# Feed-forward of the last stage: scaling h, adding the rows and the small steps of the normalisation move to GpSimd, the copy of y to ScalarE

## The edit

GpSimd scales h (without the factor -1, so the subtraction in the rounding is turned round), adds the rows to y, and makes variance and shift. ScalarE copies y out of PSUM into a new tile, `y_kept`, and TensorE waits for this copy in place of the addition. `hover` and `mv` lie in SBUF and no longer in PSUM. ScalarE waits for all transposes of a slot before it copies the first.

```diff
@@ -2079,7 +2079,8 @@
         ha, hm, hq, hscale = g.ffn["ha"], g.ffn["hm"], g.ffn["hq"], g.ffn["hscale"]
         tanh, h, pre = g.ffn["tanh4"], g.ffn["h4"], g.ffn["pre4"]
         hqT = sb("hqT", [P, NKF, P])
-        stats = sb("stats4", [P, 6])
+        stats, mv = sb("stats4", [P, 6]), sb("mv4", [P, 2])
+        y_kept, hover = sb("y_kept", [P, DM]), sb("hover", [P, FF // QB])
         vare, rstd, pause = sb("vare4", [P, 1]), sb("rstd4", [P, 2]), sb("pause4", [P, 1])
         shift = sb("shift4", [P, 2])
 
@@ -2111,9 +2112,8 @@
         own_ps = bank("own4_ps")
         cut = DM + DM // QB + FF // QB
         xa = own_ps[:, 0:DM]
-        xover, hover = own_ps[:, DM:DM + DM // QB], own_ps[:, DM + DM // QB:cut]
+        xover = own_ps[:, DM:DM + DM // QB]
         largest = own_ps[:, cut:cut + FF // QB]
-        mv = own_ps[:, cut + FF // QB:cut + FF // QB + 2]
 
         scored, scores_in = sem("scored"), sem("scores_in")
         found, removed = [sem("found0"), sem("found1")], [sem("removed0"), sem("removed1")]
@@ -2123,13 +2123,14 @@
         stats_done, mv_done = sem("stats_done3"), sem("mv_done3")
         ln3_step, shift3_done, attended = sem("ln_step3"), sem("shift_done3"), sem("attended")
         w_turned, w_kept = sem("w_turned"), sem("w_kept")
-        x_step, h_step, pool_step, ln_step = sem("x_step"), sem("h_step"), sem("pool_step4"), sem("ln_step4")
+        x_step, h_step, pool_step, stats4_done = sem("x_step"), sem("h_step"), sem("pool_step4"), sem("stats_done4")
         x_scaled, xq_done, x_turned, xT_done = sem("x_scaled"), sem("xq_done"), sem("x_turned"), sem("xT_done")
         gate_full, up_full, tanh_done, h_done = sem("gate4_full"), sem("up4_full"), sem("tanh4_done"), sem("h_done")
         silu_done = sem("silu_done")
         x_size, h_size = sem("x_size"), sem("h_size")
-        h_scaled, hq_done, h_turned, hT_done = sem("h_scaled"), sem("hq_done"), sem("h_turned"), sem("hT_done")
-        y_full, y_added, var_ready, rstd_done = sem("y4_full"), sem("y_added"), sem("var_ready4"), sem("rstd_done4")
+        h_scaled, hq_done, hT_done = sem("h_scaled"), sem("hq_done"), sem("hT_done")
+        y_full, y_added, y_taken = sem("y4_full"), sem("y_added"), sem("y_taken")
+        mv4_done, spread_step = sem("mv_done4"), sem("spread_step4")
         shift_done, finished, stored = sem("shift_done4"), sem("finished4"), sem("stored4")
 
         def by_block(a):
@@ -2257,14 +2258,15 @@
                     op.then_inc(xq_done if part == 6 else x_step, 1)
 
                 def scale_h(t, part):
+
                     if part == 0:
                         dve.wait_ge(h_done, t * 2 + 2)
                         if t:
                             dve.wait_ge(hq_done, t)
                     else:
                         dve.wait_ge(h_step, t * 3 + part)
-                    op = scaled(part, h[:, :], ha[:, :], hscale[:, :], hover, FF)
-                    op.then_inc(h_scaled if part == 3 else h_step, 1)
+                    op = scaled(part, h[:, :], None, hscale[:, :], hover, FF)
+                    op.then_inc(h_step, 1)
 
                 def silu_gate(t, a):
                     dve.wait_ge(tanh_done, t * 2 + a + 1)
@@ -2275,35 +2277,21 @@
                 def times_up(t, a):
                     dve.wait_ge(up_full, t * 2 + a + 1)
                     dve.wait_ge(silu_done, t * 2 + a + 1)
+                    if t:
+                        dve.wait_ge(h_scaled, t)
                     nc.vector.scalar_tensor_tensor(out=h[:, a * HALF:(a + 1) * HALF], in0=tanh[:, a, :], scalar=0.5,
                                                    in1=up_ps[:, 0:HALF], op0=ALU.mult,
                                                    op1=ALU.mult).then_inc(h_done, 1)
 
                 def finish(t, s, part):
-
                     if part == 0:
-                        dve.wait_ge(y_full, t + 1)
-                        if t >= 2:
-                            dve.wait_ge(finished, t - 1)
-                        nc.vector.tensor_tensor(pre[:, s, :], y_ps, g.rows[:, t, :],
-                                                ALU.add).then_inc(y_added, 1)
+                        dve.wait_ge(y_added, t + 1)
+                        nc.vector.bn_stats(stats[:, :], pre[:, s, :]).then_inc(stats4_done, 1)
                     elif part == 1:
-                        dve.wait_ge(y_added, t + 1)
-                        nc.vector.bn_stats(stats[:, :], pre[:, s, :]).then_inc(ln_step, 1)
-                    elif part == 2:
-                        dve.wait_ge(ln_step, t * 2 + 1)
-
-                        nc.vector.memset(pause[:, :], 0.0)
-                        nc.vector.bn_aggr(mv, stats[:, :]).then_inc(ln_step, 1)
-                    elif part == 3:
-                        dve.wait_ge(ln_step, t * 2 + 2)
-                        nc.vector.tensor_scalar(vare[:, :], mv[:, 1:2], LN_EPS, None,
-                                                ALU.add).then_inc(var_ready, 1)
-
-                def centre(t, s):
-                    dve.wait_ge(rstd_done, t + 1)
-                    nc.vector.scalar_tensor_tensor(out=shift[:, s:s + 1], in0=mv[:, 0:1], scalar=-1.0,
-                                                   in1=rstd[:, s:s + 1], op0=ALU.mult, op1=ALU.mult).then_inc(shift_done, 1)
+                        dve.wait_ge(stats4_done, t + 1)
+                        if t:
+                            dve.wait_ge(shift_done, t)
+                        nc.vector.bn_aggr(mv[:, :], stats[:, :]).then_inc(mv4_done, 1)
 
                 def one(t, e, attends, feeds):
                     x, y, s = e + 1, e - 2, (e - 2) % 2
@@ -2313,8 +2301,6 @@
                         total_of(t - 2, 2)
                     if attends(0):
                         search(t, 0)
-                    if feeds(2):
-                        finish(y, s, 0)
                     if attends(1):
                         remove(t - 1, 2)
                     if attends(3):
@@ -2328,7 +2314,7 @@
                     if feeds(-1):
                         round_x(x, 0)
                     if feeds(2):
-                        finish(y, s, 1)
+                        finish(y, s, 0)
                     if feeds(-1):
                         round_x(x, 1)
                     if attends(3):
@@ -2336,11 +2322,9 @@
                     if feeds(-1):
                         round_x(x, 2)
                     if feeds(2):
-                        finish(y, s, 2)
+                        finish(y, s, 1)
                     if feeds(-1):
                         round_x(x, 3)
-                    if feeds(2):
-                        finish(y, s, 3)
                     if attends(1):
                         search(t - 1, 3)
                     if feeds(0):
@@ -2363,15 +2347,11 @@
                         scale_h(e, 2)
                     if attends(0):
                         search(t, 1)
-                    if feeds(0):
-                        scale_h(e, 3)
                     if attends(1):
                         remove(t - 1, 3)
                         total_of(t - 1, 1)
                     if attends(0):
                         remove(t, 1)
-                    if feeds(2):
-                        centre(y, s)
 
                 slots(one)
 
@@ -2400,12 +2380,32 @@
                     nc.gpsimd.tensor_tensor(left[:, t % 3, :], left[:, t % 3, :], scores[:, t % 3, :],
                                             ALU.mult).then_inc(selected, 1)
 
-                def spread(t):
-                    pool.wait_ge(var_ready, t + 1)
+                def add_y(t):
+                    pool.wait_ge(y_taken, t + 1)
                     if t >= 2:
                         pool.wait_ge(finished, t - 1)
-                    nc.gpsimd.tensor_tensor(rstd[:, t % 2:t % 2 + 1], vare[:, :], g.neg_half[:, 0:1],
-                                            ALU.pow).then_inc(rstd_done, 1)
+                    nc.gpsimd.tensor_tensor(pre[:, t % 2, :], y_kept[:, :], g.rows[:, t, :],
+                                            ALU.add).then_inc(y_added, 1)
+
+                def spread(t):
+                    s = t % 2
+                    pool.wait_ge(mv4_done, t + 1)
+                    if t >= 2:
+                        pool.wait_ge(finished, t - 1)
+                    nc.gpsimd.tensor_tensor(vare[:, :], mv[:, 1:2], eps[:, :], ALU.add).then_inc(spread_step, 1)
+                    nc.gpsimd.tensor_tensor(shift[:, s:s + 1], mv[:, 0:1], minus_one[:, :],
+                                            ALU.mult).then_inc(spread_step, 1)
+                    pool.wait_ge(spread_step, t * 3 + 2)
+                    nc.gpsimd.tensor_tensor(rstd[:, s:s + 1], vare[:, :], g.neg_half[:, 0:1],
+                                            ALU.pow).then_inc(spread_step, 1)
+                    pool.wait_ge(spread_step, t * 3 + 3)
+                    nc.gpsimd.tensor_tensor(shift[:, s:s + 1], shift[:, s:s + 1], rstd[:, s:s + 1],
```

(29 more changed lines are left out.)

## What the kernel has to compute

```python
def fp4_quant_dequant(x):
    xb = x.reshape(shape[:-1] + (shape[-1] // BLOCK, BLOCK))
    scale = jnp.maximum(jnp.max(jnp.abs(xb), axis=-1, keepdims=True) / 6.0, jnp.float32(1e-12))
    xn = xb / scale
    idx = jnp.searchsorted(_MID, jnp.abs(xn))
    q = _GRID[idx] * jnp.sign(xn) * scale
    return q.reshape(shape)
...
gate = fp4_linear(x, w_gate)
y = fp4_linear(x, w_up)
h = jax.nn.silu(gate) * y
return fp4_linear(h, w_down)
...
x = _layernorm(x + _L1_attn_ref(x, ...), axis=-1)
x = _layernorm(x + _L1_ffn_ref(x, L1_ffn_w_gate, L1_ffn_w_up, L1_ffn_w_down), axis=-1)
```

## The kernel as it stood

| what | value |
|---|---|
| median of three runs | 1865.11 us |
| profiled execution, its own time | 1866.68 us |
| its span in the trace | 1864.8 us |
| VectorE busy, whole span | 1326.8 us, 71% |
| TensorE busy, whole span | 1740.7 us, 93% |
| GpSimd busy, whole span | 1090.3 us, 58% |
| ScalarE busy, whole span | 835.1 us, 45% |
| GpSimd busy from 1500 to 1600 us | 66.12 us of 100 |
| VectorE busy from 1800 to 1840 us | 20.93 us of 40 |
| two successive starts of the maximum over h on VectorE | 1602.40 and 1619.30 us |
| chain that ended last: VectorE / issue / GpSimd / TensorE | 19% / 9% / 2% / 2% of the span |

### One profiled run, no edit

One profiled execution on the slowest core, in us unless ns is written; L12 is line 12 of the kernel. 1 busy time (PEld: TensorE's weight loads), 2 busy tenths in 40 slices (PEclk: granted clock), 3 DMA queues, 4 the chain that ended last, 5 costly groups with the idle time before them and its releaser, 6 DMA issues. The chain is left out here.

```text
span 1864.8 us, 31717 instructions
## 1 busy us (share of the span) xinstructions
PE 1740.7 (93%) x11050; PEld 1476.2 (79%) x11050; DVE 1326.8 (71%) x2976; ACT 835.1 (45%) x1457; POOL 1090.3 (58%) x877
## 2 busy tenths in 40 slices
PE   4999999999879999999999998597899999999986
PEld 3888888888879999999999998584566666666654
DVE  4566666667537666666666632767899999999973
ACT  5332333332146666666565511353444444444442
POOL 2344444554478989889898710101476667666764
PEclk9999999999989999999999999799999999999997
DMA  4001111113366566566656692410000000000000
GB/s 125 12 24 47 35 35 35 35 35 111 134 205 216 193 212 197 197 212 202 211 190 210 224 362 115 148 53 1 1 1 12 1 12 12 1 12 12 9 4 22
DMA packets 53570, 180.67 MB, mean 97 GB/s; under 512 B 7415, under 2 KB 27511, under 8 KB 38359
## 3 DMA queue, kind: packets, MB, share of 16 engines
q1 hardware_dynamic: 46982, 161.49, 26.0%
q0 software_dynamic: 6480, 17.83, 2.6%
HBM read 155.96 MB, written 24.42 MB: 97 GB/s over the span
## 5 line engine op out<-in xcount | busy, mean ns | idle before, releaser
L1770 POOL TENSOR_TENSOR up_lo<-up_raw,up_hi 128x1024 fp32r<-128x1024 f32 x120 | 284.0, 2394 | 3.9 <-ACT up_hi L1577 3.9
L1709 DVE SCALAR_TENSOR_TENSOR silu<-tanh,gate_ps 128x512 f32<-128x512 f32 x120 | 82.5, 687 | 131.2 <-ACT tanh L1623 131.2
L2413 POOL TENSOR_SCALAR hm<-hm 128x704 f32<-128x704 f32 x32 | 63.1, 1973 | 156.2 <-ACT hm L2672 156.2
L1487 PE MATMUL up_ps<-x_hi,up_hi 128*128 128x256 f32 x480 | 142.0, 296 | 8.0 <-DVE h_lo L1662 5.6
L1777 POOL TENSOR_TENSOR down_lo<-down_raw,down_hi 128x2048 fp32r<-128x2048 f32 x30 | 138.6, 4619 | 0.8
L1505 PE MATMUL y_ps<-down_hi,h_hi 128*128 128x256 f32 x480 | 138.6, 289 | 0.0
L1487 PE MATMUL gate_ps<-x_hi,up_hi 128*128 128x256 f32 x480 | 135.7, 283 | 1.5 <-DVE x_lo L1656 1.5
L1509 PE MATMUL y_ps<-down_hi,h_lo 128*128 128x256 f32 x480 | 135.9, 283 | 0.0
L1507 PE MATMUL y_ps<-down_lo,h_hi 128*128 128x256 f32 x480 | 135.6, 282 | 0.0
L1490 PE MATMUL up_ps<-x_hi,up_lo 128*128 128x256 f32 x480 | 135.2, 282 | 0.0
L1490 PE MATMUL gate_ps<-x_hi,up_lo 128*128 128x256 f32 x480 | 135.1, 281 | 0.0
(11 more groups left out here) (424 smaller groups left out, 5296.8 us busy)
## 6 DMA issues: line engine op xcount, KB each, us to landing
up_raw<-in_gupT SPq DMA_DIRECT2D x66, 1024.0 KB, 5.5
down_raw<-in_downT SPq DMA_DIRECT2D x33, 1024.0 KB, 4.9
y_back<-by_token SPq DMA_DIRECT2D x8, 1024.0 KB, 5.3
xs<-dispatch SPq DMA_DIRECT2D x30, 260.0 KB, 2.8
up_one<-in_gupT SPq DMA_DIRECT2D x6, 1024.0 KB, 7.3
xT<-in_xT SPq DMA_DIRECT2D x8, 512.0 KB, 3.6
xin<-in_x SPq DMA_DIRECT2D x8, 512.0 KB, 3.5
up_two<-in_gupT SPq DMA_DIRECT2D x4, 1024.0 KB, 7.6
```

Of the source, the lines that this page charges most:

```text
L1487: nc.tensor.matmul(out, up_hi[:, m, cols], x_hi[:, d, :], start=(d == 0), stop=False)
L1770: nc.gpsimd.tensor_tensor(up_lo[:, tiles, :], up_raw[:, n * G * PIECE:(n + 1) * G * PIECE].rearrange("p (m n) -> p m n", m=G), up_hi[:, ti ...
```

## Forecast, written ahead of the run

GpSimd's loop and TensorE together were to bound the full slot at 16.2 to 16.4 us: some 16 us gained over 26 slots, about 6 us given back in the drain, net 10 to 11; 1854.5 us, between 1844 and 1867.

## Measured

Change in run time: -0.31%.

In twelve runs of each kernel on the same chips the time fell from a median of 1866.70 us to 1861.78 us; the ratio of the means is 0.9969, with a 95% interval of 0.9959 to 0.9980. The change is 0.3% faster. Its twelve runs spread from 1856.18 to 1865.66 us: the four fastest have a mean granted TensorE clock of 0.975 to 0.976, the other eight 0.971 or 0.972. The profiled execution took 1861.23 us (span 1859.5 us, clock 0.972) and belongs to the eight. All ratios in this document are of fast runs: beside two of the later experiments the kernel before also took 4474 us, twice, and these two runs are left out.

The account below looks back on a forecast made before the run.

Parts of the forecast that it names:

- VectorE sets the slot and is relieved: Last stage, full slots 16.90 us apart: VectorE, busy without a gap, sets the slot and loses about 1.4 us of work.
- The new slot of 16.2 to 16.4 us and a gain of 16 us in 26 slots: Full slots of the last stage: falling from 16.90 us, 0.6 us less in each of 26, some 16 us.
- VectorE's own work: Full slots of the last stage: VectorE's work after losing about 1.4 us, near 15.5 us a slot.
- What stops it there: Full slots: GpSimd's loop at 16.2 us and TensorE, near 16 us, together limit the new slot.
- The forecast of the loop: Maximum over h to the end of hq: 1.8, 1.4, about 0.9, 11.4 and 0.7 us, together 16.2 us.
- The forecast's reading of TensorE: Full slots: TensorE's groups follow each other almost without gaps, its own work near 16 us, a little below GpSimd's loop.
- The drain costs 1 us a slot and a longer last chain, about 6 us: Last five or six slots, attention running out: GpSimd's loop sets the pace; each slot longer, plus the chain behind last y.
- Rival, an unchanged slot and 1871 us: TensorE really full, steady slot stays at 16.90 us, only the longer drain remains: 1871 us; a slower kernel had 0.14.

## Afterwards

### Why the prediction was half right

The main cause of the outcome: taking the scaling of h and the addition to y off VectorE shortens the full slots, in which attention and the feed-forward stand side by side, from 16.90 to 16.35 us, where TensorE's own work becomes the limit; up to the end of these slots 15.4 us are gained. Of these 10.5 us are lost again in the last slots, the drain, where attention ends. There the same work lies on a longer path through GpSimd and ScalarE (5.0 us), and TensorE's lower clock costs 5.5 us more than before. This split is that of the profiled executions; four of the twelve runs of the change took 1856 to 1858 us at a higher mean clock. The forecast was 1854.5 us, between 1844 and 1867, from 1865; measured were 1861.78 us against 1866.70.

**VectorE sets the slot and is relieved: right.** It was busy for 100.00 us in 100 before and 96.47 after, and the slot moved with it.

**The new slot of 16.2 to 16.4 us and a gain of 16 us in 26 slots: right in size, and in part by luck.** Measured 16.35 us and 15.4 us; but both lengths from which the slot was forecast were off, as the next point shows. VectorE's own work was put at 15.5 us; it is about 15.8 us, an estimate from its 96.47 us in 100 and the slot of 16.35.

**What stops it there: half right.** The forecast put GpSimd's loop, from the maximum over h through GpSimd's scaling and rounding to the next maximum, at 16.2 us and TensorE a little below. It is the other way round: TensorE takes 16.35 us and the loop 15.89. With two of the six pieces of the product for y left out, 1.14 us of TensorE's work, the slot fell to 15.89 us; and the first two slots of the change behind tile 26, where attention has less to do and TensorE has gaps, take 15.89 and 15.90 us while VectorE waits 1.78 and 2.26 us for GpSimd's hq, the rounded h. The forecast of the loop held a wait that the change removes: its 11.4 us from GpSimd's first rounding step to the end of hq contain 0.41 us in which GpSimd stood still for VectorE, as this row of the kernel before shows:

```profile
1615.75 0.19 POOL L2389 TENSOR_TENSOR vare<-mv,eps 128x1 f32<-128x1 f32 x1 [0.41 <-DVE mv L2215]
```

The chain of waits names GpSimd all the same (17% of the span, TensorE 1%): in the full slot ScalarE's step of the loop stands in its list behind copies of TensorE's transposes and starts 0.47 us after GpSimd's scaling has ended, so TensorE's length reaches the loop through ScalarE. The forecast's reading of TensorE, that its groups follow each other almost without gaps, was the right one to make. The Trainium skill, in "Perfetto Trace Analysis", section "Identifying the Most-Contended Engine", warns that TensorE's busy share is no good measure of how close it is to its peak. Whether it has time to spare is another question, and here 99.29 us in 100 before the change did mean that only 0.55 us of a 16.90 us slot were left.

**The drain costs 1 us a slot and a longer last chain, about 6 us: the step that failed, by size.** It cost 10.48 us. The sum fits the longer path alone: with TensorE kept busy by products that nobody reads, so that the granted clock stays at 1.00, the drain of the change takes 90.86 us and that of the kernel before 85.84 us, a difference of 5.02 us. The parts do not fit: 2.56 us lie behind the last maximum over h, and of the slots only one is 1.24 us longer (15.88 us, the length of GpSimd's loop, against 14.64), the others 0.54 us at most, where 1 us was forecast for each of five or six. That the sum came close is luck. The missing term is the clock. The same two kernels without the added products take 99.80 and 89.32 us, so the low clock costs 8.94 us after and 3.48 us before, 5.46 us more. (The added products can delay other work, by 0.60 us in one slot of the kernel before, so these shares are estimates.) The forecast did not name the clock at all, and did not ask what a longer path does to TensorE's waits. The trace of before had the signs: a granted clock of 0.91 from 1800 to 1840 us, and two products for y of 4.71 us beside others of 3.02 us.

**Rival, an unchanged slot and 1871 us:** it did not come; TensorE had 0.55 us a slot to give.

What also belongs to the change and was not priced is ScalarE's new order, to copy the transposes of h only when those of x are done. It lengthens TensorE's wait for the copies ahead of the product for y from about 0.83 to 1.31 us in most slots of the drain. The full slots stay at 16.35 us without it. With this part alone undone the kernel took 1854.14 us, ratio 0.9923 (0.9903 to 0.9942), against 0.9969 (0.9959 to 0.9980) with it. With the scaling and the addition of the last tiles back on VectorE, and this order kept, it took 1853.12 us. Each of the two alone brings the kernel to 1853 or 1854 us; both together were not tried.

What stays open is which wait lets the clock fall in which slot. In the profiled execution of the change it fell within the product that starts at 1790.36 us: the granted clock is 1.00 in the wait of 1.31 us ahead of it and 0.50 from 1792 to 1794 us. The same wait stood before two products of 3.02 us earlier in this execution, and with the old path for the last tiles it stood before another one of 3.02 us.

### What to carry to other kernels

Work that is moved to an idle engine is free only where that engine has slack in time; in the last slots of a software pipeline the path counts and not the load, so price them by themselves, and use another placement there where it differs: the same change with the old path for the last tiles took 1853.12 us. Where a longer path makes TensorE wait, add the price of its clock. And before relieving the busiest engine, see whether the next one's groups already touch each other: they bound what can be gained, here at 0.55 us a slot, whatever engine the chain of waits names afterwards.

### What the runs showed of the hardware

Holding TensorE's clock with useless work cost less than losing it. The last product for y took 2.95 us at a granted clock of 1.00 (2.4 GHz), with products that nobody reads added to the change, and 5.76 us without them, mostly at 0.50 (1.2 GHz). These rows are that product on TensorE's timeline with the added products, the same without them, and a window inside the latter (its granted clock stands third from the end):

```profile
1839.34 2.95 PE L2563 MATMUL out_ps<-w_downT,hqT 128*128 128x256 f32 x12
```

```profile
1846.35 5.76 PE L2563 MATMUL out_ps<-w_downT,hqT 128*128 128x256 f32 x12 [1.04 <-ACT hqT L2652]
```

```profile
1848.00:1852.00 4.00, 4.00 (x9) 2.29 (x8) 0.00 (x0) 0.00 (x0) 0.00 (x0) 0.50 0.00 0
```

Ahead of the slow product TensorE had waited 7.39 us for hq, done its transposes and waited 1.04 us again. Added products of 1.7 us in such waits held the clock and brought the kernel from 1861.78 to 1853.73 us. The Trainium skill, "TensorE: Matmul & The Clock Gate", section "What's actually happening", states two levels of the clock, set by how busy the engine has been; the trace agrees, with 0.50 in the window above and 1.00 from 1500 to 1600 us. The page adds there that the same kernel runs a different number of its products at the low clock from run to run, and the twelve runs of the change agree: the mean granted clock lies at 0.975 to 0.976 in four and at 0.971 to 0.972 in eight, with times of 1856 to 1858 and 1861 to 1866 us.
